# A selective scan with a gating net: plain fp32 on TensorE, and u spread over the partitions by DMA

**Profiler page.** One profiled execution on the slowest core, in us unless ns is written; L12 is line 12 of the kernel. 1 busy time (PEld: TensorE's weight loads), 2 busy tenths in 40 slices (PEclk: granted clock), 3 DMA queues, 4 the chain that ended last, 5 costly groups with the idle time before them and its releaser, 6 DMA issues.

```text
span 1125.5 us, 11446 instructions
## 1 busy us (share of the span) xinstructions
PE 766.8 (68%) x2666; PEld 355.1 (32%) x2666; DVE 1067.0 (95%) x1046; ACT 671.6 (60%) x1031; POOL 729.4 (65%) x312
## 2 busy tenths in 40 slices
PE   4676677666667676767767676667667776776574
PEld 2332333323233242323324233242333323233141
DVE  5699999999999999999999999999999999999995
ACT  4656667475665756556575575746657466664543
POOL 2476758567585675757767576765758667585674
PEclk9789988879898788888888898888988879898787
DMA  2857576666646766576475764756656675656651
GB/s 58 203 138 183 150 166 151 158 169 166 156 120 184 166 165 149 133 191 155 136 168 163 168 153 121 181 164 162 168 138 164 157 171 125 164 147 168 169 150 38
DMA packets 72239, 172.73 MB, mean 153 GB/s; under 512 B 7808, under 2 KB 33312, under 8 KB 72224
## 3 DMA queue, kind: packets, MB, share of 16 engines
q1 hardware_dynamic: 72224, 172.57, 60.6%
HBM read 143.18 MB, written 12.58 MB: 138 GB/s over the span
## 4 chain that ended last, share of the span: by engine, by line
issue 40%; DVE 30%; PE 13%; POOL 11%; ACT 3%; DVEq 1%; DMA 1%; POOLq 0%; SPq 0%; ACTq 0%
DVE h L695 16%; POOL ch L401 10%; DVE h L676 9%; PE u_rep L803 4%; PE y L813 4%; PE work L845 2%; PE work L854 1%; PE work L847 1%; DVE stats L575 1%; DVEq L42 1%; DVE pos L662 1%; ACT decay L451 1%; DVE newton L586 1%; DVE x_res L712 1%; DMA d_rep<-delta_rows 1%
## 5 line engine op out<-in xcount | busy, mean ns | idle before, releaser
L401 POOL TENSOR_TENSOR ch<-h,C_rep 128x1024 f32<-128x1024 f32 x256 | 608.8, 2381 | 339.7 <-DVE h L695 338.7
L695 DVE TENSOR_TENSOR_SCAN h<-decay,h 128x512 f32<-128x512 f32 x512 | 610.6, 1232 | 17.8 <-ACT decay L451 17.5
L451 ACT ACTIVATE decay<-d_rep,neg_A 128x512 f32<-128x512 f32 x512 | 350.0, 691 | 347.2 <-DVE h L695 339.9
L803 PE MATMUL u_rep<-u_stack,spread 128*128 128x512 f32 x512 | 230.2, 535 | 320.1 <-DVE h L676 316.3
L676 DVE TENSOR_TENSOR h<-u_rep,B_rep 128x1024 f32<-128x1024 f32 x256 | 307.5, 1201 | 14.6 <-PE u_rep L803 13.0
L803 PEld LDWEIGHTS u_rep<-u_stack,spread 128*128 128x128 f32 x512 | 94.6, 218 | 490.1 <-DVE h L676 465.0
L813 PE MATMUL y<-ch,gather 128*32 128x512 f32 x1024 | 160.1, 755 | 6.5 <-POOL ch L401 6.5
L854 PE MATMUL work<-h_hi,w 128*128 128x512 f32 x256 | 115.6, 452 | 5.4 <-DVE h_lo L701 5.4
L854 PE MATMUL work<-h_lo,w 128*128 128x512 f32 x256 | 108.6, 424 | 0.0
L847 PE MATMUL work<-xnT,w 128*128 128x512 f32 x128 | 75.8, 678 | 3.6 <-ACT C_rep L475 1.9
L861 PE MATMUL work<-hidden,w 128*128 128x512 f32 x128 | 69.7, 672 | 0.0
(11 more groups left out here) (81 smaller groups left out, 621.4 us busy)
## 6 DMA issues: line engine op xcount, KB each, us to landing
d_rep<-delta_rows SPq DMA_DIRECT2D x256, 512.0 KB, 4.6
delta_rows<-delta SPq DMA_DIRECT2D x16, 512.0 KB, 5.7
u_stack<-u_hi SPq DMA_DIRECT2D x32, 256.0 KB, 5.9
u_stack<-u_lo SPq DMA_DIRECT2D x32, 256.0 KB, 4.1
x_in<-in_x SPq DMA_DIRECT2D x8, 512.0 KB, 5.4
x_res<-in_x SPq DMA_DIRECT2D x8, 512.0 KB, 5.6
out<-x_res SPq DMA_DIRECT2D x16, 256.0 KB, 2.4
ch<-in_k SPq DMA_DIRECT2D x1, 256.0 KB, 3.1
```

The costliest lines, as they stand in the source:

```text
L401: pool.tensor_tensor(ch[:, s % NCG, :], h[:, s % NH, :], C_rep[s // GROUPS][:], ALU.mult)\
L451: act.activation(decay[:, k, :], d_rep[:, s % ND, steps(s, k)[1]], ACT.Exp, scale=neg_A[:, s // GROUPS, g:g + 1])\
L695: dve.tensor_tensor_scan(into, a, into, initial, ALU.mult, ALU.add).then_inc(scanned[k], 1)
L803: last = pe.matmul(u_rep[:, cols(half)], sel, stack[d][:, t, cols(half)], start=True, stop=True)
```

**Old kernel.**

| | before |
|---|---|
| median time | 1129.58 us |
| time of the profiled execution | 1127.47 us |
| its span | 1125.5 us |
| VectorE (DVE) busy | 1067.0 us, 95% |
| TensorE (PE) matmul busy | 766.8 us, 68% |
| GpSimd (POOL) busy | 729.4 us, 65% |
| ScalarE (ACT) busy | 671.6 us, 60% |
| DMA traffic | 172.73 MB, mean 153 GB/s |

**Task.**

```python
xn = _layernorm(x)                                   # 8 x 1024 x 128
def _selective_scan(x, x_proj_w, dt_proj_w, dt_proj_b, A_log, Dp):
    A = -jnp.exp(A_log)                              # 128 x 16
    dbc = jnp.einsum('bld,nd->bln', x, x_proj_w)
    delta, Bm, Cm = jnp.split(dbc, [DT_RANK, DT_RANK + D_STATE], axis=-1)
    delta = softplus(jnp.einsum('blr,dr->bld', delta, dt_proj_w) + dt_proj_b)
    deltaA = jnp.exp(delta[..., None] * A)
    BX = delta[..., None] * Bm[:, :, None, :] * x[..., None]
    # h[t] = deltaA[t] * h[t-1] + BX[t]
    y = jnp.einsum('blds,bls->bld', hs, Cm)
    return y + Dp * x
s = _selective_scan(xn, ...) + _selective_scan(xn[:, ::-1], ...)[:, ::-1]
g = silu(net(xn))        # 256 -> 512 -> 512 -> 128, relu(.) * 2 between the layers
out = x + s * g
```

**Modification.** TensorE works in plain fp32: the two parts of u and of the net's hidden layer, and what makes them on ScalarE, VectorE and GpSimd, are gone, and so is the selection matrix. u is stored in DRAM like delta, and a DMA spreads it over the partitions for each unit into four SBUF buffers. TensorE writes B's replica once in each direction into the two PSUM banks that held u's, and VectorE reads it from there; ScalarE no longer copies it. The Newton step of the normalisation runs on GpSimd in five instructions, with two small ones on ScalarE. `h` has eight buffers in place of four.

The diff, cut to its core:

```diff
-    NH = 4
+    NH = 8
-    GPSIMD_TILES = (3, 2)
+    NU = 4
-        w1 = sb("w1", [P, FM, F], F32R)
+        w1 = sb("w1", [P, FM, F])
-        stack = [sb(f"u_stack{d}", [P, 2, L], F32R) for d in range(2)]
-        B_rep = [sb(f"B_rep{d}", [P, L]) for d in range(2)]
+        u = sb("u", [D, 2, L])
+        u_rows = nc.dram_tensor("u_rows", [2, D, L], F32).ap()
+        u_rep = sb("u_rep", [P, NU, L])
-        u_rep = ctx.enter_context(nc.psum_tensor("u_rep", [P, L], F32))
+        B_rep = ctx.enter_context(nc.psum_tensor("B_rep", [P, L], F32))
...
-            def stack_u(b, d):
...
+            def store_u(b, d):
+                after(sp, u_ready, 2 * b + d + 1)
+                sp.dma_start(u_rows[d], u[:, d, :]).then_inc(u_stored, 16)
+            def spread_u(b, s):
+                n = UNITS * b + s
+                d, g = s // GROUPS, group(s % GROUPS)
+                if s % GROUPS == 0:
+                    after(sp, u_stored, 16 * (2 * b + d + 1))
+                else:
+                    after(sp, bx_ready, n - NU + (2 if s % GROUPS == GROUPS - 1 else 1))
+                sp.dma_start(u_rep[:, s % NU, :],
+                             u_rows[d, g * CH:(g + 1) * CH, :].unsqueeze(0).to_broadcast([S, CH, L]))\
+                    .then_inc(u_rep_loaded[s % NU], 16)
...
                     if (now and m < UNITS) or (following and m >= UNITS):
                         spread_delta(*((i, m) if m < UNITS else (i + 1, m - UNITS)))
+                        spread_u(*((i, m) if m < UNITS else (i + 1, m - UNITS)))
...
+            def inverse(b):                       # GpSimd
+                after(pool, rough_ready, b + 1)
+                pool.tensor_tensor(square[:], rough[:], rough[:], ALU.mult).then_inc(newton_step, 1)
...
+                pool.tensor_tensor(shift[:], neg_mean[:], rstd[:], ALU.mult).then_inc(newton_step, 1)
-            def low_h1(b, half):                  # GpSimd, and the same on VectorE
...
-                elif step == "B":
-                    act.copy(B_rep[arg][:, cols(half)], src[:]).then_inc(B_ready, 1)
-                    act.activation(hidden[:, arg, :], src[:], ACT.Relu, scale=s_net[:, 0:1])
-                    act.activation(h1_hi[:, arg, :], src[:], ACT.Relu, scale=s_net[:, 0:1]).then_inc(h1_ready, 1)
+                    act.activation(h1[:, arg, :], src[:], ACT.Relu, scale=s_net[:, 0:1]).then_inc(h1_ready, 1)
-            def high_u(phase):                    # ScalarE
...
-            def inverse(b):                       # VectorE
...
-                dve.tensor_tensor(pos[:], delta[:], xnT[:], ALU.mult).then_inc(u_ready, 1)
-            def low_u(phase):
...
+                dve.tensor_tensor(u[:, d, :], delta[:], xnT[:], ALU.mult).then_inc(u_ready, 1)
             def input_term(b, s):
                 n = UNITS * b + s
-                after(dve, u_rep_ready, n + 1)
+                after(dve, u_rep_loaded[s % NU], 16 * (UNITS // NU * b + s // NU + 1))
                 if s % GROUPS == 0:
-                    after(dve, B_ready, HALVES * (2 * b + s // GROUPS + 1))
+                    after(dve, B_ready, 2 * b + s // GROUPS + 1)
                 after(dve, ch_ready, n - NH + 1)
-                dve.tensor_tensor(h[:, s % NH, :], u_rep[:], B_rep[s // GROUPS][:], ALU.mult).then_inc(bx_ready, 1)
+                dve.tensor_tensor(h[:, s % NH, :], u_rep[:, s % NU, :], B_rep[:], ALU.mult).then_inc(bx_ready, 1)
...
-            def replicate_u(b, s):
...
+            def replicate_B(b, d):
+                after(pe, xnT_ready, HALVES * (b + 1))
+                after(pe, bx_ready, UNITS * b + GROUPS * d)
+                for half in range(HALVES):
+                    last = pe.matmul(B_rep[:, cols(half)], w_B[:, d, :], xnT[:, cols(half)], start=True, stop=True)
+                last.then_inc(B_ready, 1)
...
-                    for part in (h1_hi, h1_lo):
-                        last = pe.matmul(dst[:], w1[:, t, arg * P:(arg + 1) * P], part[:, t, :],
-                                         start=(t == 0 and part is h1_hi), stop=(t == FM - 1 and part is h1_lo))
+                    if arg == 0:
+                        after(pe, h1_ready, FM * (HALVES * b + half) + t + 1)
+                    last = pe.matmul(dst[:], w1[:, t, arg * P:(arg + 1) * P], h1[:, t, :],
+                                     start=(t == 0), stop=(t == FM - 1))
...
-                        replicate_u(*((i, s) if s < UNITS else (i + 1, s - UNITS)))
+                    if s == GROUPS and now:
+                        replicate_B(i, 1)
+                    if s == UNITS and following:
+                        replicate_B(i + 1, 0)
```

More of the change, by code:

```diff
@@ L86, in build_scan_and_gate @@
         (1, (31,), "net0", 2, 0), (1, (U + 1,), "net0", 3, 0), (1, (U + 2,), "delta", 1, 0),
-        (1, (U + 2,), "delta", 1, 1), (1, (U + 3, U + 3, U + 3, U + 4), "net1", 0, 0), (1, (U + 4,), "B", 1, 0),
-        (1, (U + 5,), "B", 1, 1), (1, (U + 5, U + 5, U + 5, U + 5), "net1", 1, 0), (0, (U + 6,), "store", 0, 0),
+        (1, (U + 2,), "delta", 1, 1), (1, (U + 3, U + 3, U + 3, U + 4), "net1", 0, 0), (1, (U + 5, U + 5, U + 5, U + 5), "net1", 1, 0), (0, (U + 6,), "store", 0, 0),
         (0, (U + 6,), "store", 0, 1), (1, (U + 8,), "C", 1, 0), (1, (U + 8,), "C", 1, 1)]
     AT = dict(
[L92 to L95, removed]
+        u_1=9, statistics=9, aggregate=11, rough_rstd=12,
+        inverse=13, normalise=14, exp_0=19, small_0=20, log_0=22,
+        log1p_0=23, softplus_0=23, u_0=26, silu=30,
+        exp_1=U + 3, small_1=U + 3, log_1=U + 5, log1p_1=U + 6,
         softplus_1=U + 6, skip_term=U + 6, gate_y=U + 3)
@@ L112, in build_scan_and_gate @@
         ident = sb("ident", [P, P])
-        spread = sb("spread", [P, GROUPS // 2, P], F32R)
         gather = sb("gather", [P, PER_Q, Q])
@@ L134, in build_scan_and_gate @@
         eps = sb("eps", [P, 1])
+        half_eps = sb("half_eps", [P, 1])
         x_in = sb("x_in", [P, TILES, D])
@@ L141, in build_scan_and_gate @@
         rough = sb("rough", [P, TILES])
-        newton = sb("newton", [P, TILES])
+        square = sb("square", [P, TILES])
+        half_var = sb("half_var", [P, TILES])
+        neg_mean = sb("neg_mean", [P, TILES])
+        one_and_half = sb("one_and_half", [P, TILES])
         rstd = sb("rstd", [P, TILES])
         shift = sb("shift", [P, TILES])
-        h1_lo = sb("h1_lo", [P, FM, BANK], F32R)
-        h1_hi = sb("h1_hi", [P, FM, BANK], F32R)
-        hidden = sb("hidden", [P, FM, BANK])
+        h1 = sb("h1", [P, FM, BANK])
+        h2 = sb("h2", [P, FM, BANK])
         gate = sb("gate", [D, L])
@@ L182, in build_scan_and_gate @@
         ident_ready = sem("ident_ready")
-        spread_zero = sem("spread_zero")
-        spread_built = sem("spread_built")
         a_ordered = sem("a_ordered")
@@ L188, in build_scan_and_gate @@
         gather_ready = sem("gather_ready")
-        const_ready = sem("const_ready")
         dve_step = sem("dve_step")
@@ L208, in build_scan_and_gate @@
         u_ready = sem("u_ready")
-        u_hi_ready = sem("u_hi_ready")
-        u_lo_ready = sem("u_lo_ready")
-        u_stacked = sem("u_stacked")
         delta_stored = sem("delta_stored")
@@ L216, in build_scan_and_gate @@
         h1_ready = sem("h1_ready")
-        h1_lo_ready = [sem("h1_lo_ready_pool"), sem("h1_lo_ready_dve")]
         h2_ready = sem("h2_ready")
@@ L221, in build_scan_and_gate @@
         a_ready = [sem(f"a_ready{n}") for n in range(HALVES)]
-        u_rep_ready = sem("u_rep_ready")
+        u_stored = sem("u_stored")
+        u_rep_loaded = [sem(f"u_rep_loaded{n}") for n in range(NU)]
         bx_ready = sem("bx_ready")
@@ L242, in taken @@
                 return (h1_ready if step == "net0" else h2_ready), FM * (HALVES * b + half) + arg + 1
-            if step in ("delta", "B", "C"):
-                return {"delta": z_taken, "B": B_ready, "C": C_ready}[step], HALVES * (2 * b + arg) + half + 1
+            if step in ("delta", "C"):
+                return {"delta": z_taken, "C": C_ready}[step], HALVES * (2 * b + arg) + half + 1
             return {"turn": xnT_ready, "net2": net_out, "store": out_ready}[step], HALVES * b + half + 1
@@ L334, in units @@
                         spread_delta(*((i, m) if m < UNITS else (i + 1, m - UNITS)))
+                        spread_u(*((i, m) if m < UNITS else (i + 1, m - UNITS)))
                     if s == AT["u_1"] and now:
                         store_delta(i, 1)
-                    if s == AT["low_u_1"] + 1 and now:
-                        stack_u(i, 1)
-                    if s == AT["low_u_1"] + 2 and now:
+                    if s == AT["u_1"] + 1 and now:
+                        store_u(i, 1)
+                    if s == AT["u_1"] + 3 and now:
                         load_residual(i)
@@ L344, in units @@
                         store_delta(i + 1, 0)
-                    if s == AT["low_u_0"] + 1 and following:
-                        stack_u(i + 1, 0)
```

(107 more changed lines are left out.)

7 lines of the change are left out of this document (removed), and 2 rows, old and new, of the table body.

**Effect.** Slower: a run takes 4.3% more time than it did.

The changed kernel takes 1185.45 us (four runs, 1173.64 to 1194.73) beside 1129.38 us for the kernel before on the same chip: a ratio of 1.0427, interval 1.0382 to 1.0473. It is slower, and the time lies outside the range of the prediction. The changed kernel scatters more than the one before: this ratio, like those of the experiments, is taken from the shorter runs alone (here 1173.64 to 1181.37 us), and the execution profiled here, 1194.73 us, is one of the longer ones.

What follows compares the result with a forecast made beforehand. The prediction took VectorE to bound the kernel: 1125.5 - 73.2 - 13.0 = 1039 us of span, about 1041 measured, with the transfers' 982 to 1109 us nearly meeting it. Some 30 us for late spreads gave 1070 us, between 1040 and 1150.

Steps and rivals of the forecast that it cites:

- the transfers' rate at full share: DMA transfers: 269 GB/s scaled from one spread alone, 304 GB/s from the busiest stretch.
- the transfers' bound: DMA queue: 298 MB would take 982 to 1109 us, against 1041 us for VectorE.
- the prediction's own strongest rival: DMA holds its old mean rate, 253 GB/s; VectorE waits for u nearly every unit: about 1180 us; slower given 0.17.
- The 30 us that were added for late spreads: Spreads of u landing late, above all beside loads and stores, would add some 30 us.
- two bounds that nearly meet: The transfers at 982 to 1109 us and VectorE at 1041 us were said to nearly meet.
- VectorE's side: VectorE's work and waiting: 1125.5 - 73.2 - 13.0 = 1039 us of span, about 1041 us measured.
- 73 us of work: VectorE loses u's low part 34.7 us, the hidden layer's 20.0 and 7.9, the Newton step 10.6: 73.2 us.
- 13 us of waiting for TensorE: VectorE's wait before its products for TensorE's replica of u, 13.0 us, would go.
- The product kept its price: VectorE's product, still one operand from PSUM and one from SBUF, would stay at 1201 ns.
- B's replica hides: VectorE's new wait at each change of direction should mostly hide behind its two remaining scans; no size given.
- The lighter TensorE and ScalarE work: Savings on these two engines were said to lie off VectorE's path; no size given.

**Why the prediction was wrong, and where it was right.**

**The main cause** is the added DMA traffic: the change makes the DMA queue the kernel's limit. It adds 126 MB to 172.57 MB, and the full queue moves 250 GB/s over the span of the kernel after. The queue is 99.4% busy for 298.41 MB, and VectorE, which gave up 64 us of work, waits 150.3 us for u. With only half of u spread, by as many transfers in the same order, the kernel took 1051.71 us for 1185.45, and with all bytes and packets kept, but read as 128 rows in a row, 1048.1 us.

**The step that failed: the transfers' rate at full share.** The prediction put it at 269 to 304 GB/s and so the transfers' bound at 982 to 1109 us. Measured were 250 GB/s at 99.4%, or 252 at full share. Both figures had been scaled from stretches of 5 us of the kernel before. The 269 came from one spread alone, 105 GB/s at a share of 39%. The 304 came from 277 GB/s at 91% in a stretch that held not only spreads: a store of delta, 5.7 us to landing on the median, was issued 2 us before it, and its source and destination have a pattern of two levels.

```profile
613.12 0.49 SPq L296 DMA_DIRECT2D delta_rows<-delta  x1
```

```profile
delta_rows<-delta SPq DMA_DIRECT2D x16, 512.0 KB, 5.7
```

A short stretch can't carry such a bound: in the kernel after, spreads alone moved 230, 242 and 317 GB/s in three stretches of 30 us, all at a share of 1.03. The mean of the whole kernel before, 253 GB/s at full share, was the better figure: 298.4 MB at that rate is 1180 us, the prediction's own strongest rival, and 1185.45 us came. That the two means, 253 and 252, lie so close although the mix of transfers changed may be partly luck. The 30 us that were added for late spreads assumed two bounds that nearly meet; in fact the transfers' bound lay some 140 us above VectorE's.

**Why the rate is low stays open.** The number of bytes and packets doesn't do it, nor the one queue, nor any one choice of rows that was tried. 128 neighbouring rows, a source pattern of two levels (128 rows, 1024 numbers), went at 360 GB/s at full share over the whole kernel. Five patterns of three levels (16 by 8 rows, 1024 numbers) took 1149 to 1185 us, at 251 to 260 GB/s: with rows read sixteen times or eight, with rows close together or 64 KB apart, with every row read only once, and with 16 unbroken runs of 32 KB. The spread that the kernel needs, 8 rows sixteen times, has three levels. That the number of levels is the reason is argued from these times and not shown: a source of two levels that repeats its rows, or has gaps, wasn't tried, and how the 16 engines share out each form wasn't seen. Nor can the form be all of it, nor the addresses: the three stretches of the kernel after, with the same form and much the same rows at the same place of three batches, ran at 230 to 317 GB/s. What makes that difference isn't shown.

**A page's figure beside it.** The Trainium skill, on its page "DMA: Bandwidth & Descriptors", section "Bandwidth", gives 341 GB/s for one transfer of 1 MB from HBM, measured on another queue kind. The 347 GB/s of a stretch of the run with 128 rows in a row lie near it, the 250 of the kernel after well below; transfers of 512 KB behind one another on another queue are not that measurement, so this neither bears the figure out nor contradicts it.

**The order of the issues** was the rival theory after the result, and it carries the smaller part. With eight buffers for each kind of spread in place of four, and four of `h` in place of eight, the kernel took 1156.06 us (by ratio 1.0109 for 1.0427) and still waited 121.2 us for u. A second queue for u's spreads made it worse, 1223.12 us.

**VectorE's side was right in its work.** The prediction took 73 us of work and 13 us of waiting for TensorE off the span and came to 1041 us. Where the transfers kept up, with the spreads read as 128 rows in a row, 1048.1 us were measured, with VectorE busy for 988.8 us where 1067.0 - 73.2 = 994 follow from that sum. The 13 us of waiting did not come off: VectorE stood idle for 58.9 us of that run's span and for 58.5 before the change. The first spread of u still had to be waited for, 7.9 us in one piece, and the scans waited longer for ScalarE's decay, 25.2 us for 17.5. The scans before the change, then in that run:

```profile
L695 DVE TENSOR_TENSOR_SCAN h<-decay,h 128x512 f32<-128x512 f32 x512 | 610.6, 1232 | 17.8 <-ACT decay L451 17.5
```

```profile
L635 DVE TENSOR_TENSOR_SCAN h<-decay,h 128x512 f32<-128x512 f32 x512 | 611.8, 1235 | 25.4 <-ACT decay L422 25.2
```

That the sum came within 7 us is thus in part luck: some 5 us more of work went than was counted, and the waiting stayed. The product kept its price, 1195 ns there for 1201, with u now in SBUF and B in PSUM.

**B's replica hides**, as predicted: VectorE waited 1.7 us for it in the whole of the kernel after, and not at all where the spreads were read as 128 rows in a row. The lighter TensorE and ScalarE work, 744.5 for 766.8 us and 607.4 for 671.6, was put off the path; the chain that ended last after the change gives TensorE 1% and ScalarE 4%. No run takes that work alone.

**What to carry to other kernels.**

Before a replica moves from TensorE to the DMA, price the added bytes at the rate that the same kind of transfer, with the same source pattern, holds over a long time when the queue is full: here 250 GB/s, not what one lone transfer scaled up (269) or a mixed stretch of 5 us (304) promises. If the kernel's mean rate at full share (here 253 GB/s) gives a time above the compute bound, as it did here, take that as the likely case and not as the rival. And if a spread must be fast, try other forms of its source first: the same number of bytes in as many packets went at 360 GB/s at full share from one unbroken block of rows, though those weren't the rows that the kernel needs.

**What the runs showed of the hardware that was not expected.**

Transfers of 512 KB in equal packets differed by some 40% in rate with the source's access pattern alone edited: scaled to full share over a whole kernel, 360 GB/s for 128 neighbouring rows and 251 to 260 GB/s for the kernel's own spreads and five other patterns of 16 by 8 rows. And one and the same pattern kept different rates in different stretches of one execution, 230, 242 and 317 GB/s, with nothing else under way. The issue of a spread takes longer as well. The issues of one unit on SyncE's queue (start, length in us), first in the kernel after, then with 128 neighbouring rows:

```profile
602.27 0.52 SPq L289 DMA_DIRECT2D d_rep<-delta_rows  x1
602.84 0.60 SPq L277 DMA_DIRECT2D u_rep<-u_rows  x1
```

```profile
603.77 0.32 SPq L287 DMA_DIRECT2D d_rep<-delta_rows  x1
604.14 0.42 SPq L277 DMA_DIRECT2D u_rep<-u_rows  x1
```

0.52 and 0.60 us for the spreads of three levels, 0.32 and 0.42 for those of two. The number of levels alone doesn't set this length: a store of delta, with two, took 0.48 to 0.51 us in the kernel after. And the share of the DMA engines' time is a poor gauge of what is left: with half of u's bytes gone it still read 96.2%, while VectorE set the time at 1051.71 us.
